# Gated LoRA MLP and LoRA linear in fp32 parts: lo parts of B on VectorE, B loaded chunk by chunk, the front reordered, A_down's factors later

## The chip, the cores and the metric

One core of one Trainium2 chip runs the program. The time is device microseconds of that core for one execution; lower is better. The program runs on five engines: TensorE (PE) multiplies, ScalarE (ACT) and VectorE (DVE) copy, split and combine, GpSimd (POOL) takes a few subtractions, and SyncE (SP) issues all loads and stores.

## What is computed

The reference, cut to what matters. Each of eight sequences of 128 tokens chooses one of sixteen adapters for the first part and one of five for the second.

```python
def lora_add(base, inp, A, B):
    t = jnp.einsum('bri,bni->bnr', A[0][idx], inp)
    return base + jnp.einsum('bor,bnr->bno', B[0][idx], t) * 0.5
gate = lora_add(x @ W_gate.T, x, A_gate, B_gate)      # 512 -> 1376, rank 16
up   = lora_add(x @ W_up.T,   x, A_up,   B_up)
act  = silu(gate) * up
x = x + lora_add(act @ W_down.T, act, A_down, B_down)  # 1376 -> 512, rank 16
x = x + (x @ W.T + (x @ lora_A[label]) @ lora_B_w.T * 0.5)   # 512 -> 512, rank 32
```

## The kernel before

Everything stands transposed: features on the partitions, the 1024 tokens in the free direction. The 1376 inner features are eleven chunks (FC): ten of 128 and chunk 1 of 96, whose free rows carry adapters. fp32 values are multiplied as parts: ScalarE writes the *hi* part (a copy to fp32r), another engine the *lo* part (raw minus hi), and TensorE sums hi*hi, hi*lo and lo*hi. So each operand passes a chain: load, ScalarE, VectorE (or GpSimd), TensorE.

**Front.** Chunks 0, 1 and 2 are multiplied plainly. The adapters' t of x comes from chunk 1's free rows (`t_of_short` on VectorE, `hi_of_t` on ScalarE, `lo_of_t` on VectorE). VectorE also forms four mixes T1 to T4 of blocks of x, which ScalarE and VectorE split.

**Loop.** From chunk 3 on (FIRST_W) one `step(f)` per chunk makes gate and up by seven half products in place of eight (a Winograd scheme). In TensorE's order a step has p5, p6, p2 of the next chunk, p5's adapters, p7, p2's adapters, p1 of the next chunk, p3, its adapters, and the product with A22. ScalarE brings p5 out of PSUM (`keep_p5`) before p5's adapters may be written there; VectorE adds it (`add_kept`), makes the sums of the next chunk's weights (`sums_of`, L715) and splits them. Each chunk's stack of B factors (96 rows: hi, hi again, lo) takes ScalarE's copy of 96 x 1024 (`hi_of_b`, L475) and the lo part on the last 32 rows, which GpSimd makes (`b_lo`, L403, b_ready). B is loaded two chunks at a time into the two slots of `b_raw`, by eight DMAs (one per sequence, L303), as soon as both slots have been split.

**Down.** Ten `down_step(i)` (L942, 18 matmuls) multiply the activations, split into act_hi and act_lo, by W_down, which comes through a ring of two slots; after each stand the products with A_down (L1156), whose factors lie in `a_late`. They are loaded early (L345, after mix_lo_ready 4) and split in the step of chunk 3. B_down goes to the last 32 rows of `b_raw` and is split by L637 on ScalarE and L673 on VectorE. Then come the rest of W_down and the second linear layer (`one`).

The order on each engine is written out by hand. Every engine works through its own queue in order, semaphores join them, and a wait holds back all that stands behind it on that engine. These lines of `step` on ScalarE matter most:

```python
act.wait_ge(gate_up_done, f)
hi_of_b((f + 1) // 2 + 1, 1 - s)
keep_p5(n, s)
act.wait_ge(act_done, f)
```

and on VectorE, after the last chunk:

```python
multiply_second(LAST, FC - 1)
dve.wait_ge(b_down_hi_ready, 1)
lo(down_short_lo[SHORT:P], b_down_raw, down_short_hi[SHORT:P], b_down_ready)
```

## Time and profile before

| what | value |
|---|---|
| three runs | 240.69, 242.23, 242.44 us (median 242.23) |
| the profiled execution | 242.02 us |
| its span in the profile | 240.2 us |
| granted clock of TensorE, mean | 0.986 |
| busy: TensorE, VectorE, ScalarE, GpSimd | 95%, 65%, 45%, 13% of the span |

The span reaches from the first to the last instruction of the profile; the execution's own time is a little longer. Matmuls overlap, so a row's duration (0.39 us for one of 512 columns) is longer than the distance from one start to the next. A gap is best read from start to start.

### The profile page before, as it was taken

To read this page: it belongs to the slowest core of one execution; us is meant where nothing else is said; L and a number is where in the kernel's file an instruction comes from. 1 tells how busy PE (TensorE), PEld (TensorE's weight loads), DVE (VectorE), ACT (ScalarE), POOL (GpSimd) and SP (SyncE) were. 2 spreads that over 40 slices of the span, in tenths; PEclk is the share of its full clock that TensorE was granted. 3 is DMA by queue.
4 is the path that set the end of the run, shared out by engine and by line. 5 is a ranking of instruction groups with operands and counts; after the bars stand their busy time and mean duration, and the time that the engine had idled before them with its cause. 6 is when DMAs were issued, how large, how long until landed. Compare 5 with 4: busy or idle time off the path is not lost.

```text
span 240.2 us, 3156 instructions
## 1 busy us (share of the span) xinstructions
PE 228.2 (95%) x1105; PEld 189.9 (79%) x1105; DVE 155.5 (65%) x217; ACT 109.1 (45%) x165; POOL 31.5 (13%) x17
## 2 busy tenths in 40 slices
PE   7699789996999899999999999999999999999995
PEld 3579778874888688888888888888888888888885
DVE  2589978994799599977876599331126992040264
ACT  5585845683575557466645576221121540020230
POOL 1001900703040303033030000000000300000000
PEclk9999979999799999999999999999999999999999
DMA  4984035334023303512130322466111100000017
GB/s 156 356 258 156 0 90 162 90 96 125 0 87 100 121 0 104 146 56 87 49 108 18 113 89 62 148 233 248 44 48 44 44 0 3 0 0 0 3 59 291
DMA packets 15792, 22.77 MB, mean 95 GB/s; under 512 B 2082, under 2 KB 10178, under 8 KB 15778
## 3 DMA queue, kind: packets, MB, share of 16 engines
q1 hardware_dynamic: 15778, 22.59, 29.1%
q8 instruction: 8, 0.13, 0.2%
q14 instruction: 6, 0.05, 0.1%
HBM read 20.48 MB, written 2.10 MB: 94 GB/s over the span
## 4 chain that ended last, share of the span: by engine, by line
PE 64%; issue 25%; POOL 5%; SPq 2%; DMA 1%; DVE 0%; ACT 0%; POOLq 0%; ACTq 0%
PE psum L942 30%; PE psum L993 21%; POOL b_stacks L403 5%; PE psum L1156 4%; PE psum L1177 2%; PE psum L1225 2%; SPq L303 2%; PE psum L1006 2%; PE psum L952 2%; DMA b_raw<-b_gate_up 1%; PE psum L1240 1%; DVE full L738 0%; ACT full L510 0%; POOL warm L405 0%; DVE full L933 0%
## 5 line engine op out<-in xcount | busy, mean ns | idle before, releaser
L993 PE MATMUL psum<-parts,w_hi 128*128 128x512 f32 x224 | 71.0, 398 | 0.9 <-DVE full L738 0.6
L942 PE MATMUL psum<-parts,w_hi 128*128 128x512 f32 x176 | 47.9, 394 | 1.9 <-DVE parts L673 1.9
L993 PEld LDWEIGHTS psum<-parts,w_hi 128*128 128x128 f32 x224 | 40.6, 192 | 8.7 <-issue 1.8
L993 PE MATMUL psum<-parts,w_lo 128*128 128x512 f32 x112 | 44.3, 395 | 0.0
L403 POOL TENSOR_TENSOR b_stacks<-b_raw,b_stacks 32x1024 fp32r<-32x1024 f32 x11 | 28.9, 2633 | 95.0 <-ACT b_stacks L475 95.0
L942 PEld LDWEIGHTS psum<-parts,w_hi 128*128 128x128 f32 x176 | 33.2, 191 | 9.3 <-ACT w_hi L534 2.3
L673 DVE TENSOR_TENSOR w_lo<-w_raw,w_hi 128x256 fp32r<-128x256 f32 (+4 forms) x45 | 21.9, 509 | 26.4 <-ACT w_hi L613 22.1
L942 PE MATMUL psum<-parts,w_lo 128*128 128x512 f32 x88 | 27.1, 390 | 0.0
L738 DVE TENSOR_TENSOR full<-psum,full 128x512 f32<-128x512 f32 x24 | 16.5, 689 | 14.9 <-PE psum L993 7.5
L993 PEld LDWEIGHTS psum<-parts,w_lo 128*128 128x128 f32 x112 | 21.3, 190 | 4.8
L942 PE MATMUL psum<-early_act,w_hi 128*128 128x512 f32 x88 | 23.7, 391 | 0.0
L673 DVE TENSOR_TENSOR parts<-full,parts 128x1024 fp32r<-128x1024 f32 (+1 forms) x18 | 19.7, 1104 | 5.7 <-ACT parts L493 2.8
L942 PEld LDWEIGHTS psum<-parts,w_lo 128*128 128x128 f32 x88 | 16.5, 188 | 3.5
L942 PEld LDWEIGHTS psum<-early_act,w_hi 128*128 128x128 f32 x88 | 16.2, 188 | 3.4 <-issue 0.3
L613 ACT CAST w_hi<-w_raw 128x384 fp32r<-128x384 f32 x10 | 5.1, 514 | 26.1 <-PE psum L942 21.4
L1006 PEld LDWEIGHTS psum<-t_both,b_stacks 96*128 96x128 f32 x64 | 12.1, 193 | 5.9 <-ACT full L510 3.5
L475 ACT CAST b_stacks<-b_raw 96x1024 fp32r<-96x1024 f32 x11 | 11.4, 1048 | 11.3 <-DMA b_raw<-b_gate_up 8.8
L1006 PE MATMUL psum<-t_both,b_stacks 96*128 96x256 f32 x64 | 13.1, 290 | 2.6 <-ACT full L510 2.6
L715 DVE TENSOR_TENSOR sums<-w_raw 128x256 f32<-128x256 f32 x16 | 14.6, 949 | 0.0
L942 PE MATMUL psum<-early_act,w_lo 128*128 128x512 f32 x44 | 13.6, 389 | 0.0
L982 PE MATMUL psum<-parts,early_act 128*128 128x256 f32 x96 | 12.8, 297 | 0.0
L982 PEld LDWEIGHTS psum<-parts,early_act 128*128 128x128 f32 x96 | 12.6, 206 | 0.1
(103 smaller groups left out, 285.8 us busy)
## 6 DMA issues: line engine op xcount, KB each, us to landing
w_raw<-w_gate_up SPq DMA_DIRECT2D x10, 512.0 KB, 3.4
b_raw<-b_gate_up SPq DMA_DIRECT2D x40, 96.0 KB, 2.3
full<-x_t SPq DMA_DIRECT2D x6, 512.0 KB, 6.0
w_raw<-w_down SPq DMA_DIRECT2D x11, 256.0 KB, 2.9
out_t<-full SPq DMA_DIRECT2D x7, 256.0 KB, 2.3
full<-x_t SPq DMA_DIRECT2D x4, 256.0 KB, 4.0
w_raw<-w_one SPq DMA_DIRECT2D x4, 256.0 KB, 2.7
full<-a_down SPq DMA_DIRECT2D x8, 88.0 KB, 2.1
```

What stands on the lines that cost most here:

```text
L303: sp.dma_start(b_raw[b % 2:STACK:2, 0:chunks, b // 2 * 2 * P:(b // 2 + 1) * 2 * P], b_gate_up[bass.ds(seq[b], 1), bass.ds(pair, 1), :, 0:c ...
L403: nc.gpsimd.tensor_tensor(last, b_raw[2 * GROUP:STACK, slot, :], last.bitcast(F32), ALU.subtract).then_inc(b_ready, 1)
L475: nc.scalar.copy(b_stack[:, slot, :], b_raw[0:STACK, slot, :]).then_inc(b_hi_ready, 1)
L613: nc.scalar.copy(ring_hi[slot][:, 0:H - P], raw[:, 0:H - P]).then_inc(down_hi_ready, 1)
L673: nc.vector.tensor_tensor(out, raw, hi.bitcast(F32), ALU.subtract).then_inc(ready, 1)
L715: nc.vector.tensor_tensor(by_chunk(sum_of(out)), a, b, op).then_inc(sum_ready, 1)
L738: return nc.vector.tensor_tensor(out, bank, out, ALU.add).then_inc(ready, 1)
L942: mm = nc.tensor.matmul(out[:, n, :], w, v[:, n, :], start=first and w is w_h and v is v_h, stop=False)
L982: mm = nc.tensor.matmul(out, w[:, k, g, q, :], v[:, k, tok], start=k == 0 and j == 0 and w is short_hi and v is x_hi, stop=k == HC - 1 and ...
L993: mm = nc.tensor.matmul(out, w, v[k], start=first and k == 0 and w is w_h and v is v_hi, stop=closes and k == 1 and w is w_l, skip_group_c ...
L1006: mm = nc.tensor.matmul(out[:, j * PAIR:(j + 1) * PAIR], b_stack[:, s, (2 * q + g) * P:(2 * q + g + 1) * P], t_stacks[g][:, q * PAIR:(q + ...
L1156: mm = nc.tensor.matmul(t_banks[:, n, :], a, v[0:rows, n, :], start=first and v is act_hi[f], stop=last and v is act_lo[f])
```

## The change

It has four parts.

1. GpSimd's eleven subtractions for B go to VectorE (`lo_of_b`).
2. B is loaded one chunk at a time, each slot with its own semaphore, as soon as that slot has been split: eight DMAs per chunk in place of eight per pair of chunks.
3. VectorE's and ScalarE's first part is reordered. The first adapters' t, the mixes, the sums for chunk 3 and the lo parts of T3 and T4 change places. Chunk 0's activation goes to a row of `full` and is split in the step of chunk 5; chunks 3, 4 and 5 are split in the steps of chunks 6, 7 and 8. In `step` ScalarE takes `keep_p5` ahead of `hi_of_b`. Three banks of PSUM change places (p2, p5, p3).
4. A_down's factors are loaded after the last late lo part, into halves of `w_raw` and `b_raw`, and split behind the last chunk's activation. B_down is loaded after that. W's first two pieces come later as well (`load_one`).

```diff
+        first_act = full[:, 4, :]
+        silu = full[:, 5, :]
-        silu = full[:, 4, :]
-        a_down_raw = full[:, 2:4, :].rearrange("p a b -> p (a b)")[:, 0:SEQS * FC * RANK]
+        a_down_raw = [raw[:, 0:PAIRS_OF_SEQS * FC * RANK] for raw in (w_raw[:, 0, :], b_raw[:, 1, :])]
...
+        split = [1, 2, 0] + list(range(3, FC))
...
-            def load_b(pair, seq, chunks=2):
+            def load_b(pair, c):
                 for b in range(SEQS):
-                    sp.dma_start(b_raw[b % 2:STACK:2, 0:chunks, b // 2 * 2 * P:(b // 2 + 1) * 2 * P],
+                    sp.dma_start(b_raw[b % 2:STACK:2, c, b // 2 * 2 * P:(b // 2 + 1) * 2 * P],
...
             load_gate_up(2, 0)
-            load_b(0, seq)
+            load_b(0, 0)
+            load_b(0, 1)
             sp.wait_ge(short_lo_ready, 6)
             load_gate_up(3, 1)
-            sp.wait_ge(b_ready, 2)
-            load_b(1, seq)
+            sp.wait_ge(b_ready, 1)
+            load_b(1, 0)
             sp.wait_ge(w_lo_ready, PIECES + 1)
             load_gate_up(4, 0)
-            sp.wait_ge(mix_lo_ready, 4)
-            for b in range(SEQS):
-                sp.dma_start(a_down_raw[:, b * FC * RANK:(b + 1) * FC * RANK],
...
+            sp.wait_ge(b_ready, 2)
+            load_b(1, 1)
+            sp.wait_ge(b_ready, 3)
+            load_b(2, 0)
             with sp.Fori(2, PAIRS) as pair:
                 sp.wait_ge(b_ready, 2 * pair)
-                load_b(pair, seq)
+                load_b(pair, 1)
                 sp.wait_ge(late_lo_ready, 4 * pair - 6)
                 load_gate_up(2 * pair + 1, 1)
+                sp.wait_ge(b_ready, 2 * pair + 1)
+                load_b(pair + 1, 0)
...
             sp.wait_ge(late_lo_ready, 2 * (FC - FIRST_W))
-            for k in range(2):
-                load_one(k)
-            sp.wait_ge(b_ready, FC)
+            for b in range(SEQS):
+                sp.dma_start(a_down_raw[b % 2][:, b // 2 * FC * RANK:(b // 2 + 1) * FC * RANK],
+                             a_down[bass.ds(seq[b], 1), :, :].rearrange("i p n -> (i p) n")).then_inc(a_down_loaded, 16)
+            for i in (2, 3):
+                sp.wait_ge(down_lo_ready, i - 1)
+                load_down(order[i], i % 2)
+            sp.wait_ge(a_down_lo_ready, 2)
             for b in range(SEQS):
                 sp.dma_start(b_down_raw[b % 2:GROUP:2, b // 2, :],
...
-            def b_lo(f, slot):
-                pool.wait_ge(b_hi_ready, f + 1)
...
 # ScalarE, step(f)
+                act.wait_ge(act_done, f)
+                keep_p5(n, s)
                 act.wait_ge(gate_up_done, f)
-                hi_of_b((f + 1) // 2 + 1, 1 - s)
-                keep_p5(n, s)
-                act.wait_ge(act_done, f)
-                if FIRST_W < f <= LATE:
-                    hi_of_act(f - 1, halves(act_row(f - 1)))
+                hi_of_b(f + 1)
                 keep_p5_adapted(n, s)
...
+                if f in split_in:
+                    hi_of_act(split_in[f], halves(first_act if f == 5 else act_row(split_in[f])))
...
 # ScalarE, last chunk
             silu_of_c12(LAST, FC - 1)
+            hi_of_a_down(0)
+            hi_of_a_down(1)
             act.wait_ge(b_down_loaded, 16 * SEQS)
             nc.scalar.copy(down_short_hi[SHORT:P], b_down_raw).then_inc(b_down_hi_ready, 1)
-            hi_of_one(0)
-            hi_of_one(1)
             for i in range(2, FC - 1):
...
 # VectorE
+            def lo_of_b(f):
+                dve.wait_ge(b_hi_ready, f + 1)
+                last = b_stack[2 * GROUP:STACK, f % 2, :]
+                lo(last, b_raw[2 * GROUP:STACK, f % 2, :], last, b_ready)
...
 # VectorE, step(f)
                 add_kept(kept[0], up_bank(s), u2_kept)
+                if f == FIRST_W:
+                    lo_of_mix(3, T4)
+                lo_of_b(f + 1)
                 sums_of(n, 1 - s)
-                if FIRST_W < f <= LATE:
-                    lo_of_act(f - 1, halves(act_row(f - 1)))
...
                 c12(n, f, s)
+                if f == FIRST_W:
+                    lo_of_act(2, up_banks(0))
+                if f in split_in:
+                    lo_of_act(split_in[f], halves(first_act if f == 5 else act_row(split_in[f])))
...
 # VectorE, last chunk
             multiply_second(LAST, FC - 1)
+            lo_of_a_down(0)
+            lo_of_a_down(1)
             dve.wait_ge(b_down_hi_ready, 1)
             lo(down_short_lo[SHORT:P], b_down_raw, down_short_hi[SHORT:P], b_down_ready)
-            lo_of_one(0)
-            lo_of_one(1)
...
 # TensorE
+            a_down_after = {2: (0, 2), 3: (3, 4), 4: (5,), 5: (6,), 6: (7, 8), 7: (9, 10)}
             for i in range(1, FC - 3):
                 down_step(i, i % 2)
-                a_down_step(order[i])
+                if i == 2:
+                    pe.wait_ge(a_down_lo_ready, 2)
+                for f in a_down_after.get(i, ()):
+                    pe.wait_ge(act_lo_ready, split.index(f) + 1)
+                    a_down_step(f, first=f == 0)
```

The engines' orders, as the programs issue them. First ScalarE in the step of chunk 3 (b_stacks is the stack of B, full<-psum the copies of p5), before:

```order
L475 CAST b_stacks<-b_raw 96x1024 [waits b_loaded,gate_up_done]
L510 COPY full<-psum 128x512 [waits p5_done]
L514 COPY full<-psum 128x512 [waits p5_adapted,act_done]
L501 CAST w_hi<-sums 128x512 [waits sum_ready]
L518 COPY full<-psum 128x512 [waits p2_adapted]
L505 CAST w_hi<-sums 128x512 [waits sum_ready]
L506 CAST w_hi<-w_raw 128x256
```

and after:

```order
L504 COPY full<-psum 128x512 [waits p5_done,act_done]
L469 CAST b_stacks<-b_raw 96x1024 [waits b_loaded0,gate_up_done]
L508 COPY full<-psum 128x512 [waits p5_adapted]
L495 CAST w_hi<-sums 128x512 [waits sum_ready]
L512 COPY full<-psum 128x512 [waits p2_adapted]
L499 CAST w_hi<-sums 128x512 [waits sum_ready]
L500 CAST w_hi<-w_raw 128x256
```

The copy of p5 (waits p5_done) now stands ahead of the copy of B, and it waits for act_done too.

Then ScalarE behind the last chunk's second silu (w_hi<-w_raw 128x384 and 128x128 are W_down's, b_stacks B_down's), before:

```order
L526 ACTIVATE full<-full 128x512 [waits c12_ready]
L637 CAST b_stacks<-b_raw 32x2048 [waits b_down_loaded]
L621 CAST w_hi<-w_raw 128x512 [waits one_loaded0]
L621 CAST w_hi<-w_raw 128x512 [waits one_loaded1]
L613 CAST w_hi<-w_raw 128x384 [waits down_loaded0,down_step_done]
L614 CAST w_hi<-w_raw 128x128
L493 CAST parts<-full 128x1024 [waits act_done]
```

and after:

```order
L520 ACTIVATE full<-full 128x512 [waits c12_ready]
L595 CAST a_late<-w_raw 128x44x16 [waits a_down_loaded]
L595 CAST a_late<-b_raw 128x44x16 [waits a_down_loaded]
L629 CAST b_stacks<-b_raw 32x2048 [waits b_down_loaded]
L603 CAST w_hi<-w_raw 128x384 [waits down_loaded0,down_step_done]
L604 CAST w_hi<-w_raw 128x128
L487 CAST parts<-full 128x1024 [waits act_done]
```

A_down's two copies (a_late) have come in ahead of B_down's, and the two copies of W (waits one_loaded) are gone from here.

Last, VectorE from the mixes on (full<-full are mixes, t_both is t's lo part, parts the mixes' lo parts), before:

```order
L692 TENSOR_TENSOR full<-full 128x2x512 x2
L692 TENSOR_TENSOR full<-full 128x2x512 [waits mix_ready]
L790 SCALAR_TENSOR_TENSOR sums<-psum,own_sb 32x1024 [waits t_done,own_loaded]
L692 TENSOR_TENSOR full<-full 128x2x512 [waits mix_ready]
L673 TENSOR_TENSOR t_both<-sums,t_both 32x1024 [waits t_hi_ready]
L673 TENSOR_TENSOR parts<-full,parts 128x1024 [waits mix_hi_ready] x2
L790 SCALAR_TENSOR_TENSOR sums<-psum,own_sb 32x1024 [waits t_done]
L673 TENSOR_TENSOR parts<-full,parts 128x1024 [waits mix_hi_ready]
```

and after:

```order
L684 TENSOR_TENSOR full<-full 128x2x512 x2
L665 TENSOR_TENSOR b_stacks<-b_raw,b_stacks 32x1024 [waits b_hi_ready]
L786 SCALAR_TENSOR_TENSOR sums<-psum,own_sb 32x1024 [waits t_done,short_lo_ready,own_loaded]
L665 TENSOR_TENSOR b_stacks<-b_raw,b_stacks 32x1024 [waits b_hi_ready]
L665 TENSOR_TENSOR t_both<-sums,t_both 32x1024 [waits t_hi_ready]
L684 TENSOR_TENSOR full<-full 128x2x512 [waits mix_ready] x2
L786 SCALAR_TENSOR_TENSOR sums<-psum,own_sb 32x1024 [waits t_done]
L665 TENSOR_TENSOR parts<-full,parts 128x1024 [waits mix_hi_ready]
```

Two lo parts of B have come in, and two of the four mixes have gone behind t's first lo part.

## Rows read from the trace of the kernel before

**Rows 1.** Page, busy time: engine, us (share of the span), instructions

```profile
PE 228.2 (95%) x1105; PEld 189.9 (79%) x1105; DVE 155.5 (65%) x217; ACT 109.1 (45%) x165; POOL 31.5 (13%) x17
```

**Rows 2.** Waits of TensorE: who <- whom: us in total, times, longest

```profile
PE psum L1006 <- ACT full L510: 2.6, 2, 1.8
```

**Rows 3.** Windows of 10 us: busy time and count by engine, PEclk, DMA share, GB/s

```profile
30.00:40.00 10.00, 8.80 (x41) 7.82 (x42) 8.54 (x8) 5.58 (x6) 0.03 (x1) 0.83 0.44 132
...
60.00:70.00 10.00, 10.00 (x42) 8.26 (x41) 8.41 (x15) 7.25 (x12) 1.08 (x1) 0.84 0.15 52
```

**Rows 4.** Timeline: start, duration, engine, line, operation, [idle before <- releaser]; 23 to 31 us

```profile
23.21 6.82 POOL L403 TENSOR_TENSOR b_stacks<-b_raw,b_stacks 32x1024 fp32r<-32x1024 f32 x2 [21.94 <-ACT b_stacks L475]
...
27.83 3.27 DVE L673 TENSOR_TENSOR t_both<-sums,t_both 32x1024 fp32r<-32x1024 f32 x1
...
31.20 1.18 PE L961 MATMUL psum<-t_both,b_stacks 96*128 96x256 f32 x8 [2.58 <-issue]
```

**Rows 5.** Timeline of VectorE, three single pieces

```profile
37.25 1.22 DVE L673 TENSOR_TENSOR t_both<-sums,t_both 32x1024 fp32r<-32x1024 f32 x1
...
82.68 1.94 DVE L715 TENSOR_TENSOR sums<-w_raw 128x256 f32<-128x256 f32 x2
...
114.25 0.81 DVE L715 TENSOR_TENSOR sums<-w_raw 128x256 f32<-128x256 f32 x2
```

**Rows 6.** Timeline of TensorE and ScalarE, 55 to 59 us

```profile
55.51 0.39 PE L993 MATMUL psum<-parts,w_lo 128*128 128x512 f32 x1
...
56.17 1.04 ACT L475 CAST b_stacks<-b_raw 96x1024 fp32r<-96x1024 f32 x1 [2.44 <-DMA b_raw<-b_gate_up]
...
57.12 0.57 ACT L510 COPY full<-psum 128x512 f32<-128x512 f32 x1
...
58.56 0.70 PE L993 MATMUL psum<-parts,w_hi 128*128 128x512 f32 x2 [0.32 <-DVE full L738]
```

**Rows 7.** Chain that ended last: start, duration, what, count

```profile
84.53 0.24 PE psum L1006 x2
...
143.75 0.91 PE psum L1156 x4
...
144.66 4.08 PE psum L942 x18
```

**Rows 8.** Timeline of ScalarE and TensorE, 80 to 83 us

```profile
80.51 1.05 ACT L475 CAST b_stacks<-b_raw 96x1024 fp32r<-96x1024 f32 x1 [2.08 <-DMA b_raw<-b_gate_up]
...
80.92 0.39 PE L993 MATMUL psum<-parts,w_lo 128*128 128x512 f32 x1
...
82.91 0.70 PE L993 MATMUL psum<-parts,w_hi 128*128 128x512 f32 x2 [0.32 <-DVE full L738]
```

**Rows 9.** Window of one loop step on VectorE: length, busy, count, PEclk, DMA, GB/s

```profile
82.07:91.69 9.62, 9.58 (x15) 1.00 0.12 40
```

**Rows 10.** Timeline of the DMA queue of SyncE: start, duration of the issues, count

```profile
13.60 5.97 SPq L303 DMA_DIRECT2D b_raw<-b_gate_up  x8
...
114.60 5.42 SPq L303 DMA_DIRECT2D b_raw<-b_gate_up  x8
...
131.48 5.43 SPq L367 DMA_DIRECT2D b_raw<-b_down  x8
```

**Rows 11.** DMA issues: tiles, queue, count, KB each, median us to landing

```profile
b_raw<-b_down SPq DMA_DIRECT2D x8, 32.0 KB, 2.0
```

**Rows 12.** Timeline of ScalarE and VectorE, copies and lo parts around 142 us

```profile
66.36 1.54 ACT L602 CAST a_late<-full 128x704 fp32r<-128x704 f32 x2
...
67.93 1.69 DVE L673 TENSOR_TENSOR a_late<-full,a_late 128x704 fp32r<-128x704 f32 x2
...
141.92 1.91 ACT L637 CAST b_stacks<-b_raw 32x2048 fp32r<-32x2048 f32 x1
...
143.87 2.29 DVE L673 TENSOR_TENSOR t_both<-b_raw,b_stacks 32x2048 fp32r<-32x2048 f32 x1 [0.30 <-ACT b_stacks L637]
...
149.32 0.76 DVE L673 TENSOR_TENSOR w_lo<-w_raw,w_hi 128x384 fp32r<-128x384 f32 x2
```

More of the change, by code:

```diff
@@ L167, in gated_lora_mlp_then_lora_linear @@
         a_one_loaded = sem("a_one_loaded")
-        b_loaded = sem("b_loaded")
+        b_loaded = [sem(f"b_loaded{s}") for s in range(2)]
         b_down_loaded = sem("b_down_loaded")
@@ L368, in _ @@
                              b_down[bass.ds(seq[b], 1), :, :].rearrange("i p n -> (i p) n")).then_inc(b_down_loaded, 16)
-            for i in (2, 3):
-                sp.wait_ge(down_lo_ready, i - 1)
-                load_down(order[i], i % 2)
             label = indices(1, LABELERS)
+            sp.wait_ge(b_ready, FC)
             sp.wait_ge(b_down_ready, 1)
@@ L381, in _ @@
                 if i == LATE:
+                    for k in range(2):
+                        load_one(k)
                     sp.wait_ge(act_lo_ready, FC)
@@ L602, in hi_of_a_down @@
                 nc.scalar.copy(a_down_parts(a_down_hl, 0, s), a_down_loaded_columns(s)).then_inc(a_down_hi_ready, 1)
-            step(FIRST_W)
-            hi_of_a_down(0)
-            hi_of_a_down(1)
-            for f in range(FIRST_W + 1, FC - 1):
+            for f in range(FIRST_W, FC - 1):
                 step(f)
@@ L626, in _ @@
             hi_of_down(1, 16, 1)
+            act.wait_ge(act_done, FC - 1)
             keep_p5(LAST, 0)
-            act.wait_ge(act_done, FC - 1)
             keep_p5_adapted(LAST, 0)
@@ L843, in lo_of_a_down @@
                 lo(a_down_parts(a_down_hl, 1, s), a_down_loaded_columns(s), a_down_parts(a_down_hl, 0, s), a_down_lo_ready)
-            step(FIRST_W)
-            lo_of_a_down(0)
-            lo_of_a_down(1)
-            for f in range(FIRST_W + 1, FC - 1):
+            for f in range(FIRST_W, FC - 1):
                 step(f)
@@ L1040, in p7, with step @@
                 pe.wait_ge(u2_kept, n)
+                pe.wait_ge(mix_lo_ready, 3)
                 seventh(up_bank(s), s, S3, of_mix(mix_hi, T3), of_mix(mix_lo, T3)).then_inc(u3_done, 1)
-            def step(f, s, left):
+            def step(f, s, left, left_before=None):
                 n = f - FIRST_W + 1
+                if left_before is not None:
+                    pe.wait_ge(*left_before)
                 p5(n, s)
@@ L1110, in _ @@
                 gate_up_adapters(2, 0, g, out)
-            pe.wait_ge(act_lo_ready, 2)
+            pe.wait_ge(act_done, 1)
             p2(1, 1)
@@ L1160, in _ @@
             down_step(0, 0, first=True)
-            pe.wait_ge(a_down_lo_ready, 2)
-            a_down_step(0, first=True)
+            a_down_after = {2: (0, 2), 3: (3, 4), 4: (5,), 5: (6,), 6: (7, 8), 7: (9, 10)}
             for i in range(1, FC - 3):
                 down_step(i, i % 2)
-                a_down_step(order[i])
-            pe.wait_ge(act_lo_ready, FC)
-            for i in range(FC - 3, FC - 1):
-                a_down_step(order[i])
+                if i == 2:
+                    pe.wait_ge(a_down_lo_ready, 2)
+                for f in a_down_after.get(i, ()):
+                    pe.wait_ge(act_lo_ready, split.index(f) + 1)
+                    a_down_step(f, first=f == 0)
             a_down_step(1, SHORT, last=True).then_inc(t_done, 1)
```

116 lines of the change are left out of this document (57 added, 59 removed).

## The prediction

> **What bounds the kernel now.** Read first the page's line of busy times: TensorE works 228.2 us of a span of 240.2 [rows 1]. So only three things can move the time: gaps on TensorE, TensorE at a lower clock, and the ends. The profiled execution took 242.02 us, 1.8 us more than its span; the median of the three runs is 242.23 us. I reckon in times of the span and take the sum against 242.02.
>
> Next the waits of TensorE. The longest in the list is at L1006, 2.6 us in two pieces behind a copy of ScalarE [rows 2]; another of 2.6 us, ahead of L961, comes first in time. The windows of ten us then show the granted clock at 0.83 and 0.84 in the two stretches that follow the longest gaps [rows 3]. A share of 0.83 over 10 us is 3.4 us at 1.2 instead of 2.4 GHz, so half of that, 1.7 us, is lost each time.
>
> The first gap is 28.6 to 31.2 us. The adapters of chunks 0 and 1 wait for both pieces of B and for the parts of t. GpSimd is at the two lo parts of B until 30.0 us, and VectorE needs 3.27 us for a lo part of t [rows 4], where the same form alone takes 1.22 us [rows 5].
>
> The second gap is in the step of chunk 3. The last matmul ahead of it starts at 55.51; with 0.23 us from start to start (4.08/18) and 0.24 us of adapters between [rows 7] the next product would begin at 55.98, and it begins at 58.56: 2.58 us late. ScalarE tells why: at 56.17 it copies B after 2.44 us of waiting for its load, and only then, at 57.12, the result of p5 that TensorE's next adapters need [rows 6]. The third gap, in the step of chunk 5, is the same: 80.92 + 0.23 + 0.24 = 81.39 against 82.91, 1.52 us late, behind a copy of B at 80.51 [rows 8]. From there to the end of the last product TensorE doesn't wait.
>
> **The change, part by part.** *Lo parts of B on VectorE.* Eleven operations of GpSimd (32 x 1024) go and eleven come to VectorE, 1.22 us each by the nearest row [rows 5]; the low bound is 1.1 us (its rate when queued without a break), the high bound the 3.27 us of [rows 4]. I take 1.2, as GpSimd is then silent. What comes back: beside a running GpSimd operation the pair of sums takes 1.94 us, without one 0.81 us [rows 5]. So a step of the loop costs VectorE 1.2 - 1.1 = 0.1 us more. In the step from 82.07 to 91.69 us VectorE is busy all of its 9.6 us [rows 9], one lo part of an activation included; a step of TensorE is 42 products at 0.23 and four pairs of adapters at 0.24 [rows 7], 10.6 us. VectorE stays below it: no cost in the steady steps, except where a single link gets tight (below).
>
> *B chunk by chunk.* One issue of a two-chunk load takes 5.97/8 = 0.75 us, one of a single chunk 5.42/8 = 0.68 us [rows 10]. At the start that makes 16 issues, 13.60 to 24.5 us, where 8 ended at 19.6. Landing adds 2.0 us or a little more (the nearest row is that of B_down's loads [rows 11]), so chunk 1 of B is there at 26.7 us. ScalarE copies it in order, so it waits: copy 26.8 to 27.8, T1's hi part to 28.7, t's two copies to 29.7 and 30.8; VectorE splits B until 29.0 and t from 29.8 to 31.0. TensorE starts at 31.1 instead of 31.2. So the first gap keeps its length, with the DMA issues in GpSimd's place, and I let the drop of the clock stand. Both ends: if the copy of B were never waited for, t would be ready about 28.4 and 2.7 + 1.7 us would be won; if each single-chunk issue took the full 0.75, 1.1 us would be lost.
>
> The Trainium skill, "DMA: Bandwidth & Descriptors", section "Anatomy of one DMA", gives a fixed cost of about 2.0 us per DMA that does not shrink with its size. The trace's landing times and issue times agree that half the bytes cost nearly a whole DMA. By that rule halving the loads wins nothing at the start.
>
> *The front reordered.* I carried the queues on by the same durations (0.6 us for 512 columns and 1.05 for 1024 on ScalarE; 0.6 and 1.2 on VectorE). VectorE: T2 and T4 mixed by 33.3; t of the second group 34.8 to 36.0; its lo part at 38.4; sums 40.4 to 42.1; the two multiplications to 44.5; the lo parts of B of chunks 2 and 3 at 46.3 and 47.5. TensorE comes to chunk 2's adapters at 47.0 and chunk 3's at 49.3, so neither waits. p5 of chunk 3 starts at 50.97 against 51.54: 0.57 us won. Then VectorE's own order bites: c11 (51.7), the late parts (52.6), T3's lo part (53.8), chunk 4's front lo part (54.4), while TensorE is ready for p2 of chunk 4 at 53.75. Cost 0.75 us.
>
> *p5's copy ahead of B's on ScalarE.* This removes the second and third gaps: p5's copy runs at about 52.4 us and no longer behind a load. It now waits for the previous step's last multiplication (act_done); behind it stand the copy of B and p5's second copy. In the step of chunk 4 it comes 3.3 us into the step and the sum behind it ends about 4.4 us into it, just where p7 wants it (0.1 us), and B's lo part is ready at 5.9 against 5.8: 0.2 us for both. In later steps VectorE is free 2.3 us into a step and the slack is 0.6 to 0.9 us. The loads of B are ahead: chunk 5's B lands at about 59.4 and is used at 66. So: second gap +2.58, the clock's drop after it +1.71, third gap +1.52, less 0.75 and 0.2, and 0.57 from the front. Won by the last chunk: 5.4 us. The splitting of chunks 0 to 5 moves 1.2 us operations between steps that have room: 0.
>
> *A_down's factors later.* Here something new comes. ScalarE finishes the last chunk's second silu and starts B_down's hi part at 141.92, without waiting for the load [rows 12]. Now two copies of A_down's factors stand between, and B_down's load may be issued only after both lo parts of A_down, since it lands on rows of b_raw that hold half of them. ScalarE is in order: chunk 2's hi part of W_down (i = 2) stands behind the copy that waits for B_down, and VectorE has B_down's lo part ahead of W_down's. In the times of the kernel before:
> - ScalarE's two copies of A_down, 1.54 us [rows 12]: 141.9 to 143.5. VectorE is free at 143.57 (0.30 us ahead of its operation at 143.87) and needs 1.69 us [rows 12]: 145.3.
> - eight issues for B_down, 5.43 us by the same eight issues before [rows 10], and 2.0 us to landing [rows 11]: 152.7.
> - B_down's hi part 1.91, its lo part 2.29, then W_down's two lo pieces 0.76 [rows 12]: 157.7.
> TensorE is through with the second product of the down stage at 144.66 + 4.08 = 148.74 [rows 7], less the 0.91 us of A_down's products, which have moved behind: 147.8. The third product needs down_lo_ready 3. It stands still from 147.8 to 157.7: 9.9 us. Nothing covers it, since A_down's first products come after that product in the queue. The low end is 8.5 us (landings 0.5 earlier and each link 0.1 us shorter), the high end 11.5 (VectorE late by a us and slower landings). What follows is in time: the next W_down chunks wait in w_raw, and B_down's and A_one's loads have 30 us of room.
>
> The clock: gaps of about 2.6 us cost 1.7 us each [rows 3], the third of 1.5 us nothing. A gap of 9.9 us costs at least 1.7; as the drop might already be there when TensorE starts again, the high end is double, 3.4. I take 1.7.
>
> The Trainium skill, "TensorE: Matmul & The Clock Gate", section "The HAM clock gate", says that an idle array goes to 1.2 GHz and returns only after sustained work. By the rows of the two drops the sum holds 1.7 us for this; by the rule the whole first part after the gap would be slow as well, which is the high end.
>
> **Sum.** 242.02 - 5.4 + 9.9 + 1.7 = 248.2 us.
>
> **Rivals.**
> 1. *The new chain hides* (the other side, faster). The third product is ready in time where B_down has landed by 147.8 - 0.76 - 2.29 - 1.91 = 142.8, its last issue ended by 140.8 us. Then the front's gain is all that counts: 242.0 - 5.4 = 236.6. For it speaks that ScalarE waited for no load at this place before [rows 12]; against it that the first issue now comes behind VectorE's split of A_down, at 145.3.
> 2. *VectorE becomes the bound in the loop.* If the operation at its side costs 3.27 us as in [rows 4], a step with a split activation is 9.6 - 1.1 + 3.3 = 11.8 us against 10.6, four such steps: 4.8 us. Against it: no GpSimd operation runs then. Time 253.0.
> 3. *Chunkwise loading doesn't do what it says*: the second gap stays because the load of chunk 4's B is issued only after chunk 2's lo part (46.3), lands at 53.9 and what stands behind it on VectorE is late, so that gap and drop remain. That takes back 2.6 + 1.7 - 0.75 = 3.5 us: 251.7. The order on ScalarE speaks against it.
>
> **How the numbers follow.** Forecast 0.82 (its own range 246 to 250.5), rival 1 0.06, rival 2 0.06, rival 3 0.06. The range 245.5 to 251.8 reaches to rival 3 and holds both ends of the stall and the clock. Leaving out 236.6 and 253, it leaves about 0.15 outside. A measurement of this kernel tells about 1% from no change. Faster by over 1% is rival 1, 0.06; within 1% (under 244.7) only a forecast with every term at its good end, 0.02; slower 0.92.
>
> **What would show it.** In the profile after: a gap of TensorE of 8.5 to 11.5 us ahead of the third product of the down stage, released by VectorE's lo part of w_lo, with ScalarE waiting for the load of B_down; a drop of the clock behind it; a first gap near 29 us still there, now with ScalarE waiting for B's second load; no gap behind a copy of p5; pairs of sums at 0.8 us; the last chunk's p5 about 5.4 us earlier than before. It is wrong if the down stage runs without a gap, or if TensorE waits in every step of the loop for VectorE.

## The result, and the profile after

| kernel | runs | median us | range us |
|---|---|---|---|
| before | 4 | 242.08 | 240.69 to 242.44 |
| after | 4 | 249.93 | 249.31 to 251.01 |

The changed kernel is slower: the ratio is 1.034, with an interval of 1.028 to 1.040. Any of these kernels now and then runs some per cent slower at a lower granted clock, and the ratios in this document leave such executions out. The changed kernel's profiled execution took 249.46 us, 7.44 us more than the one of before (242.02), with a span of 247.5 us and a mean granted clock of 0.971.

The page's line of busy times of the changed kernel (engine, us, share of the span, instructions), beside [rows 1]:

```profile
PE 228.9 (92%) x1105; PEld 190.4 (77%) x1105; DVE 157.8 (64%) x228; ACT 108.3 (44%) x165; POOL 2.6 (1%) x6
```

TensorE has the same work and the same busy time within 0.7 us. GpSimd is as good as empty. The span grew by 7.3 us, so all but 0.7 us of the growth is idle time of TensorE. The list of its waits (who <- whom: us in total, times, longest) says which:

```profile
PE psum L949 <- DVE w_lo L665: 9.4, 1, 9.4
...
PE psum L968 <- ACT t_both L475: 1.2, 1, 1.2
PE psum L1000 <- DVE w_lo L665: 0.9, 1, 0.9
PE psum L1000 <- DVE early_act L665: 0.8, 1, 0.8
```

The wait behind a copy of ScalarE of [rows 2] is gone. One wait of 9.4 us has come, and two small ones. The timeline of TensorE (start, duration, operation, [idle before <- releaser]) shows where the large one lies:

```profile
141.78 0.61 PE L949 MATMUL psum<-early_act,w_lo 128*128 128x512 f32 x2
151.78 1.65 PE L949 MATMUL psum<-early_act,w_hi 128*128 128x512 f32 x3 [9.38 <-DVE w_lo L665]
```

The row at 151.78 is the first of the third product of the down stage. The chain that ended last shows what it waited for (start, duration, what):

```profile
138.10 1.62 DVE a_late L665 x2
...
139.88 0.53 SPq L373
...
144.74 1.95 DMA b_raw<-b_down
...
146.72 1.90 ACT b_stacks L629
...
148.65 2.29 DVE t_both L665
...
150.97 0.77 DVE w_lo L665 x2
...
151.78 7.24 PE psum L949 x18
```

Read it from the top: VectorE splits A_down's factors, only then may SyncE issue B_down's eight loads (L373, the eighth begins at 144.74), the last lands after 1.95 us, ScalarE copies it, VectorE splits it, and only behind that come W_down's two lo pieces for which TensorE waits. It is the chain of the prediction, link by link.

The last row holds a second cost. The same eighteen matmuls take 7.24 us here and 4.08 in [rows 7]. The windows of TensorE (stretch, length, busy us and count by engine, PEclk, DMA share, GB/s) give the reason:

```profile
140.00:147.00 7.00, 2.40 (x11) 1.66 (x9) 0.00 (x0) 0.28 (x1) 0.00 (x0) 1.00 0.18 38
147.00:152.00 5.00, 0.22 (x1) 0.22 (x2) 3.32 (x4) 4.83 (x7) 0.00 (x0) 0.57 0.00 0
152.00:157.00 5.00, 5.00 (x12) 3.91 (x13) 2.67 (x4) 0.00 (x0) 0.00 (x0) 0.50 0.52 134
157.00:158.00 1.00, 1.00 (x4) 0.74 (x3) 0.00 (x0) 0.00 (x0) 0.00 (x0) 0.54 1.07 324
```

The granted clock fell inside the gap. A mean of 0.57 over 147 to 152 is 0.7 us at full clock and 4.3 at half, so it fell at about 147.7. It stayed at 0.50, which is 1.2 of 2.4 GHz, until about 157.9 (0.54 over the last of these windows), so the first 6.1 us of the work behind the gap were slow.

The gain stands ahead of all this. The last chunk's p5 began at 131.96 us in the kernel before (the chain that ended last):

```profile
131.96 4.11 PE psum L993 x18
```

and in the changed kernel (the same view) at 126.55, 5.41 us earlier:

```profile
126.55 4.11 PE psum L1000 x18
```

The balance: -5.41 up to here, +9.4 for the gap, +3.16 for the clock (7.24 - 4.08), together 7.15 of the 7.3 us by which the span grew.

### The profile page after: what moved, and what is told of

Its sections match the earlier page's. It is cut to its first block, busy times and chain, and to the rows that moved or that the text cites. A ratio compares the mean times of both kernels' runs of the same rounds, so it can differ in the third digit from the quotient of the medians.

```text
span 247.5 us, 3271 instructions
## 1 busy us (share of the span) xinstructions
PE 228.9 (92%) x1105; PEld 190.4 (77%) x1105; DVE 157.8 (64%) x228; ACT 108.3 (44%) x165; POOL 2.6 (1%) x6
## 4 chain that ended last, share of the span: by engine, by line
PE 73%; DVE 9%; SPq 7%; DMA 4%; ACT 3%; issue 3%; DVEq 0%
PE psum L949 31%; PE psum L1000 26%; PE psum L1168 4%; SPq L305 4%; PE psum L1013 3%; DMA full<-x_t 2%; PE psum L1189 2%; PE psum L1237 2%; DVE parts L665 2%; DVE w_lo L665 2%; SPq L373 2%; PE psum L959 2%; PE psum L968 1%; DVE full L734 1%; DVE t_both L665 1%
## 5 line engine op out<-in xcount | busy, mean ns | idle before, releaser
L949 PE MATMUL psum<-early_act,w_hi 128*128 128x512 f32 x88 | 25.9, 420 | 9.4 <-DVE w_lo L665 9.4
L949 PEld LDWEIGHTS psum<-early_act,w_hi 128*128 128x128 f32 x88 | 17.6, 206 | 13.6 <-DVE w_lo L665 9.8
L665 DVE TENSOR_TENSOR b_stacks<-b_raw,b_stacks 32x1024 fp32r<-32x1024 f32 x11 | 13.3, 1216 | 2.1 <-ACT b_stacks L469 1.9
L949 PE MATMUL psum<-early_act,w_lo 128*128 128x512 f32 x44 | 14.5, 412 | 0.0
L989 PE MATMUL psum<-parts,early_act 128*128 128x256 f32 x96 | 11.8, 283 | 0.0
L989 PEld LDWEIGHTS psum<-parts,early_act 128*128 128x128 f32 x96 | 11.7, 192 | 0.1
L918 DVE TENSOR_TENSOR full<-psum,full 128x1024 f32<-128x1024 f32 x4 | 4.8, 1220 | 10.0 <-PE psum L1189 9.9
```

What stands on the lines that cost most here:

```text
L665: nc.vector.tensor_tensor(out, raw, hi.bitcast(F32), ALU.subtract).then_inc(ready, 1)
L949: mm = nc.tensor.matmul(out[:, n, :], w, v[:, n, :], start=first and w is w_h and v is v_h, stop=False)
L989: mm = nc.tensor.matmul(out, w[:, k, g, q, :], v[:, k, tok], start=k == 0 and j == 0 and w is short_hi and v is x_hi, stop=k == HC - 1 and ...
```

## The experiments

Each median is given with its ratio to the kernel before on the same chip and the interval of that ratio. Unless said otherwise an edit is made to the changed kernel. In the experiment that fills the gap forty matmuls on data that nothing reads are added; all others do the work of the kernel in another order or on another engine.

The runs were made on several chips, and the front of a kernel varies by up to 3 us from one execution to the next. So one stretch is also compared profile by profile, from the start of chunk 2's adapters to the start of the last chunk's p5 adapters (read from each timeline of TensorE). It holds the loop and leaves out the front and the down stage:

| kernel | from | to | loop, us |
|---|---|---|---|
| before | 47.11 | 135.90 | 88.79 |
| after | 45.52 | 130.50 | 84.98 |
| run 1 | 46.99 | 131.92 | 84.93 |
| run 2 | 48.67 | 133.62 | 84.95 |
| run 3 | 47.09 | 132.06 | 84.97 |
| run 4 | 46.63 | 131.88 | 85.25 |
| run 5 | 47.14 | 137.24 | 90.10 |
| run 6 | 48.38 | 138.23 | 89.85 |
| run 7 | 46.92 | 142.66 | 95.74 |
| run 8 | 43.88 | 128.83 | 84.95 |
| run 9 | 43.03 | 126.89 | 83.86 |

The changed kernel and runs 1 to 3 have the same program up to here, and their loops agree within 0.05 us.

### 1. B_down behind two products of the down stage

```diff
 # SyncE: load_down for i = 4 and 5 ahead of A_one's loads
 # ScalarE (VectorE's lo part likewise)
             hi_of_a_down(1)
-            act.wait_ge(b_down_loaded, 16 * SEQS)
-            nc.scalar.copy(down_short_hi[SHORT:P], b_down_raw).then_inc(b_down_hi_ready, 1)
             for i in range(2, FC - 1):
...
+                if i == 3:
+                    act.wait_ge(b_down_loaded, 16 * SEQS)
+                    nc.scalar.copy(down_short_hi[SHORT:P], b_down_raw).then_inc(b_down_hi_ready, 1)
```

> The changed kernel, with B_down's hi and lo parts moved behind W_down's fourth chunk (i = 3) on ScalarE and VectorE, and W_down's loads 4 and 5 issued ahead of the wait for B_down's parts. Theory (the chain through A_down and B_down makes the gap): the gap of 9.2 us ahead of the third product and the 3.2 us that this product takes longer both go; 249.9 - 12.4 = 237.5 us, and no gap over 1 us between the loop and the end. Rival (TensorE waits for W_down's third chunk itself, its load being late): the gap stays, 250 us.

Measured: 239.19 us (237.59 to 241.26, 10 runs), ratio 0.989 (0.985 to 0.994). Timeline of TensorE and ScalarE in this kernel:

```profile
143.23 0.62 PE L954 MATMUL psum<-early_act,w_lo 128*128 128x512 f32 x2
143.68 1.07 PE L954 MATMUL psum<-early_act,w_hi 128*128 128x512 f32 x4
...
172.27 1.20 PE L954 MATMUL psum<-parts,w_hi 128*128 128x512 f32 x4 [0.77 <-DVE w_lo L669]
```

```profile
149.40 1.90 ACT L638 CAST b_stacks<-b_raw 32x2048 fp32r<-32x2048 f32 x1 [3.85 <-DMA b_raw<-b_down]
```

The third product starts at 143.68 right behind the second. ScalarE still stands 3.85 us at B_down's load, and nobody waits for it. So the place of two operations, one in ScalarE's queue and one in VectorE's, made the gap; the loads of W_down's chunks 4 and 5, which this edit also issues earlier, belong to later products. The 10.7 us between the medians answer to the profiles: gap and clock 9.4 + 3.2 = 12.6, less 1.4 us by which the second product ended later in this execution (row 143.23 against 141.78), less a new wait of 0.8 at 172.27, leaves 10.4.

### 2. B_down behind one product

```diff
             for i in range(2, FC - 1):
...
+                if i == 2:
+                    act.wait_ge(b_down_loaded, 16 * SEQS)
```

> The changed kernel, with B_down's parts moved behind the third chunk (i = 2) only, the loads left as they are. Theory: the third product runs at once; the fourth waits for W_down's fourth chunk behind B_down's lo part, about 3.2 us, and the fifth for its load, which is issued behind A_one's, about 3.7 us. Together 6.9 us of gaps in place of 9.2; the time 245.5 to 247.5 us, by whether the clock falls once. Rival (only the third product's wait counts): the gaps are gone and the time is that of the run with B_down behind the fourth chunk, 237.5 us.

Measured: 245.59 us (245.14 to 247.28, 5 runs), ratio 1.016 (1.009 to 1.024). Timeline of TensorE:

```profile
155.87 1.37 PE L951 MATMUL psum<-early_act,w_hi 128*128 128x512 f32 x4 [4.43 <-DVE w_lo L666]
...
164.30 1.20 PE L951 MATMUL psum<-parts,w_hi 128*128 128x512 f32 x4 [0.66 <-DVE w_lo L666]
```

The gap moved to the fourth product and shrank from 9.38 to 4.43 us. The third product (4.08) and the products with A_down behind it (1.84) now run inside the old gap, and B_down's load took 2.91 us to land in this execution and not 1.95: 9.38 - 4.08 - 1.84 + 0.96 = 4.42. The second row is the wait of the fifth product, whose W_down was loaded behind A_one's eight loads: 0.66 us, where 3.7 was expected; for the first 3.2 was. The granted clock fell behind this gap too (0.68 over 156 to 158 us, 0.50 over 158 to 160), 1.7 us more. So the stall followed the two operations to their new place, and one product of room isn't enough.

### 3. The gap filled with matmuls

```diff
             for i in range(1, FC - 3):
+                if i == 2:
+                    for _ in range(40):
+                        nc.tensor.matmul(psum[:, 5, :], warm[:, 0:P], warm[:, :], start=True, stop=True)
                 down_step(i, i % 2)
```

> The changed kernel, with 40 matmuls on the warm-up tile (bf16, 512 columns, a bank that nobody reads) in TensorE's queue ahead of the third product of the down stage. At 0.22 us each they fill 8.7 us of the gap of 9.2. Theory (the third product takes 7.2 us in place of 4.1 because the clock is at its low level): it takes 4.1 us again, the clock stays at 1.0, and the time is 249.9 - 3.0 = 246.9 us. Rival (the product is slow for another reason, as the weights' loads or what VectorE and the DMAs do beside it): it stays at 7 us and the time at 249.9 or above.

Measured: 248.34 us (247.42 to 249.55, 4 runs), ratio 1.027 (1.019 to 1.036). Timeline of TensorE, then the third product in the chain:

```profile
144.03 8.58 PE L1177 MATMUL psum<-warm 128*128 128x512 bf16 x39
153.86 1.20 PE L949 MATMUL psum<-early_act,w_hi 128*128 128x512 f32 x4 [1.25 <-DVE w_lo L665]
```

```profile
153.86 4.39 PE psum L949 x18
```

The third product took 4.39 us and not 7.24: 2.85 us came from the clock, and it is had back where TensorE is kept busy. Between the medians only 1.6 us show. The profile tells the part that is missing: from the last chunk's p5 to the end of the third product it is 30.1 us here (128.11 to 158.25) and 32.5 in the changed kernel (126.55 to 159.02), 2.3 us less; but that p5 itself began 1.6 us later, which is spread of the front (below). The clock is a real term and the smaller one.

### 4. The copy of B first again, in the changed kernel

```diff
-                act.wait_ge(act_done, f)
-                keep_p5(n, s)
                 act.wait_ge(gate_up_done, f)
                 hi_of_b(f + 1)
+                act.wait_ge(act_done, f)
+                keep_p5(n, s)
```

> The changed kernel, with ScalarE's copy of B ahead of the copy of p5 again in each step; B is still loaded chunk by chunk. Theory as in the prediction (the order on ScalarE removed the two gaps): the gap in the step of chunk 3 comes back, 2.6 us and the clock's 1.7, 253 to 254 us. Rival (the earlier load of B removed them): the copy of chunk 4's B starts at about 52.5 us, p5's copy ends at 54.1, and TensorE wants it at 54.7: no gap, 249.9 to 250.4 us.

Measured: 250.58 us (250.16 to 250.91, 4 runs), ratio 1.037 (1.029 to 1.045); 0.65 us over the changed kernel. Timeline of ScalarE and of TensorE:

```profile
53.39 1.04 ACT L469 CAST b_stacks<-b_raw 96x1024 fp32r<-96x1024 f32 x1 [1.16 <-DMA b_raw<-b_gate_up]
54.34 0.58 ACT L504 COPY full<-psum 128x512 f32<-128x512 f32 x1
```

```profile
58.08 0.50 PE L1013 MATMUL psum<-t_both,b_stacks 96*128 96x256 f32 x2 [0.44 <-DVE b_stacks L665]
```

The prediction's reason falls here. With the old order the gaps of [rows 6] and [rows 8] don't come back. The load of chunk 4's B is there at 53.4, not at 56.2 as in [rows 6], and the copy of p5 behind it is early enough. This order costs the wait of 0.44 us shown, 0.27 us of the loop's length; the intervals of the two ratios overlap.

### 5. The copy of p5 first, in the kernel before

```diff
+                act.wait_ge(act_done, f)
+                keep_p5(n, s)
                 act.wait_ge(gate_up_done, f)
                 hi_of_b((f + 1) // 2 + 1, 1 - s)
-                keep_p5(n, s)
-                act.wait_ge(act_done, f)
```

> The kernel before, with ScalarE's copy of p5 ahead of the copy of B in each step, and nothing else. Theory as in the prediction (the order on ScalarE holds p5's copy back): both gaps go, 242.1 - 2.6 - 1.5 - 1.7 = 236.3 us. Rival (the late load of B is the cause): chunk 4's B still lands at 56.1, GpSimd's lo part ends at 59.6, and the gap moves to the adapters of p2 at 57.4: 2.2 us in place of 2.6, the clock's drop stays, 241 to 242 us.

Measured: 243.01 us (241.32 to 244.68, 4 runs), ratio 1.005 (0.999 to 1.011): no gain. Timeline of ScalarE and of TensorE:

```profile
53.65 0.57 ACT L510 COPY full<-psum 128x512 f32<-128x512 f32 x1
56.23 1.06 ACT L475 CAST b_stacks<-b_raw 96x1024 fp32r<-96x1024 f32 x1 [2.01 <-DMA b_raw<-b_gate_up]
```

```profile
59.77 0.50 PE L1006 MATMUL psum<-t_both,b_stacks 96*128 96x256 f32 x2 [2.21 <-POOL b_stacks L403]
```

The copy of p5 runs at 53.65, as wanted, and the gap moved 1.2 us on, to the products that use B, with the same drop of the clock (0.83 over 60 to 70 us). Two more gaps of this kind stand at 84.27 (1.41 us) and 106.83 (1.08 us), and the loop became 1.3 us longer. With run 4 this settles it: the order on ScalarE alone neither makes the gain nor is needed for it. The late load of B was the cause. The issues of chunk 4's B (with chunk 5's, in one load or right behind), in the DMA queue's timeline of the kernel before, of the changed kernel and of run 7 (below), where GpSimd makes the lo parts:

```profile
48.48 5.80 SPq L303 DMA_DIRECT2D b_raw<-b_gate_up  x8
```

```profile
45.39 11.20 SPq L305 DMA_DIRECT2D b_raw<-b_gate_up  x16
```

```profile
44.86 11.20 SPq L305 DMA_DIRECT2D b_raw<-b_gate_up  x16
```

In the kernel before, GpSimd had split chunk 2's B at 44.88, and the load waited for chunk 3's as well, until 48.24. Loading chunk by chunk starts it 3.1 us earlier with VectorE's lo parts, and 3.6 with GpSimd's in run 7. Chunk 6's B, which made the third gap, is issued from 57.52 on in place of 72.10.

### 6. The lo parts of B on GpSimd again

```diff
+            for f in range(FC):
+                pool.wait_ge(b_hi_ready, f + 1)
+                last = b_stack[2 * GROUP:STACK, f % 2, :]
+                nc.gpsimd.tensor_tensor(last, b_raw[2 * GROUP:STACK, f % 2, :], last.bitcast(F32), ALU.subtract).then_inc(b_ready, 1)
...
-                lo_of_b(f + 1)
                 sums_of(n, 1 - s)
```

> The changed kernel, with the lo parts of B on GpSimd again at their old duration of 2.4 us. Theory (moving them to VectorE costs and gives nearly nothing, as it gives back the sums' 1.1 us): within 1 us of the changed kernel, 249 to 251 us; pairs of sums at 1.9 us again; the first gap begins as before behind GpSimd. Rival (VectorE is the tight engine in the loop and gains from being relieved): more than 1 us faster, under 249. Second rival (GpSimd's slower part holds p2's adapters back in each step): over 252.

Measured: 256.5 us (254.97 to 257.24, 4 runs), ratio 1.060 (1.055 to 1.065), 6.6 us over the changed kernel. Timeline of the step at 91 us, GpSimd, VectorE and TensorE:

```profile
91.53 2.59 POOL L409 TENSOR_TENSOR b_stacks<-b_raw,b_stacks 32x1024 fp32r<-32x1024 f32 x1 [9.52 <-ACT b_stacks L473]
...
91.82 3.04 DVE L715 TENSOR_TENSOR sums<-w_raw,sums 128x256 f32<-128x256 f32 x2
...
94.17 0.51 PE L1013 MATMUL psum<-t_both,b_stacks 96*128 96x256 f32 x2 [1.23 <-POOL b_stacks L409]
```

In this order GpSimd's result comes too late for p2's adapters in four steps, from this one on: 3.6 us together, and the loop is 4.9 us longer than the changed kernel's. The rest of the 6.6 us isn't shown to be GpSimd's. Chunk 2's adapters began at 48.38 here and at 45.52 there, but with the changed kernel's own front they began anywhere up to 48.67 (run 2). The pair of sums takes 3.04 us where it takes 0.88 alone.

### 7. The same, with the copy of B first

```diff
 # run 6, and
-                act.wait_ge(act_done, f)
-                keep_p5(n, s)
                 act.wait_ge(gate_up_done, f)
                 hi_of_b(f + 1)
+                act.wait_ge(act_done, f)
+                keep_p5(n, s)
```

> The changed kernel, with the lo parts of B on GpSimd and ScalarE's copy of B ahead of the copy of p5, B loaded chunk by chunk. With GpSimd alone, and p5's copy first, the time was 256.5 us: p2's adapters waited 0.8 to 1.2 us for GpSimd in every step. Theory (VectorE is needed only because the copy of B now stands behind p5's copy): with the copy of B first GpSimd is ready 3.5 us into a step, 2.3 us ahead of p2's adapters, and the waits in the loop go; 250 to 252 us. Rival (GpSimd's operation itself, at VectorE's cost, makes the loss): 255 to 257 us.

Measured: 259.51 us (257.78 to 260.96, 4 runs), ratio 1.078 (1.068 to 1.088). I had thought that GpSimd's operation came late because B's copy had been put behind p5's. With B's copy first it got worse: the loop is 10.8 us longer than the changed kernel's. Timeline of all engines:

```profile
52.42 1.04 ACT L473 CAST b_stacks<-b_raw 96x1024 fp32r<-96x1024 f32 x1
53.37 0.58 ACT L508 COPY full<-psum 128x512 f32<-128x512 f32 x1
53.55 2.57 POOL L409 TENSOR_TENSOR b_stacks<-b_raw,b_stacks 32x1024 fp32r<-32x1024 f32 x1 [5.91 <-ACT b_stacks L473]
53.84 2.83 DVE L669 TENSOR_TENSOR w_lo<-w_raw,w_hi 128x512 fp32r<-128x512 f32 x1
...
56.81 1.19 PE L1000 MATMUL psum<-parts,w_hi 128*128 128x512 f32 x2 [3.04 <-DVE w_lo L669]
...
91.57 2.38 POOL L409 TENSOR_TENSOR b_stacks<-b_raw,b_stacks 32x1024 fp32r<-32x1024 f32 x1 [8.19 <-ACT b_stacks L473]
...
91.88 2.62 DVE L753 TENSOR_TENSOR full<-full 128x512 f32<-128x512 f32 x1
...
94.53 0.59 ACT L508 COPY full<-psum 128x512 f32<-128x512 f32 x1 [3.04 <-DVE full L753]
...
95.17 0.51 PE L1013 MATMUL psum<-t_both,b_stacks 96*128 96x256 f32 x2 [0.74 <-ACT full L508]
```

The first two rows tell the loading by chunks from the change of engine: with the lo parts on GpSimd and B's copy first, chunk 4's B is copied at 52.42 without a wait for its load, and p5 right behind it. So the second gap needs neither VectorE nor the new order to go; the loading by chunks is enough. What comes in its place is GpSimd's operation at 53.55: VectorE's lo part beside it lasts 2.83 us where the same form takes 0.68, TensorE waits 3.04 us for it, and the granted clock is 0.81 and 0.85 in the windows of 50 to 60 and 60 to 70 us.

In the later step GpSimd's operation (91.57) now begins ahead of p5's copy (94.53), where in run 6 it came after it (91.53, the copy at 89.92). So it stands beside another operation of VectorE, a multiplication of 0.69 us that lasts 2.62. It ends at 94.50, 0.55 us behind the end of GpSimd's (93.95), as if it had hardly begun before that. The copy of p5 waits for that multiplication, and TensorE for the copy. The lo part of W ends 0.55 us behind GpSimd's too (56.67 against 56.12). So in these rows VectorE isn't slowed in proportion beside GpSimd; it stands, and the time lost depends on who waits for the operation that is hit.

The Trainium skill, "SBUF — State Buffer", section "Who interferes with whom", says that a VectorE instruction with both inputs in SBUF contends with a GpSimd instruction that reads SBUF, and that the later one is blocked outright. The three rows of VectorE, here and in run 6, are of that kind, and the end times agree.

### 8. Run 1, and the first two chunks of B loaded together

```diff
-            load_b(0, 0)
-            load_b(0, 1)
+            for b in range(SEQS):
+                sp.dma_start(b_raw[b % 2:STACK:2, 0:2, b // 2 * 2 * P:(b // 2 + 1) * 2 * P],
+                             b_gate_up[bass.ds(seq[b], 1), bass.ds(0, 1), :, 0:2, :]
+                             .rearrange("i f p c n -> (i f p) c n")).then_inc(b_loaded[0], 16)
```

> The kernel with B_down behind the fourth chunk of W_down, and the first two chunks of B loaded together by eight DMAs as in the kernel before. Theory (the sixteen issues make the first gap in the changed kernel): both pieces of B are there at 22 us, the parts of t are ready at about 28.2 and the gap at 29 us is gone. The loop starts up to 2.5 us earlier; of this the wait for chunk 2's split activation ahead of the fifth chunk may keep a part. 1 to 3 us faster than with B_down moved alone, 234.5 to 236.5 us. Rival (t's chain through the mixes on VectorE and ScalarE sets the gap): no difference.

Measured: 235.06 us (234.4 to 235.91, 4 runs), ratio 0.972 (0.968 to 0.977), 4.1 us under run 1. In the changed kernel ScalarE's timeline had said at the first gap:

```profile
26.88 1.05 ACT L469 CAST b_stacks<-b_raw 96x1024 fp32r<-96x1024 f32 x1 [4.95 <-DMA b_raw<-b_gate_up]
```

In this kernel TensorE's timeline reads without a gap there:

```profile
23.83 5.92 PE L996 MATMUL psum<-parts,early_act 128*128 128x256 f32 x48
29.59 1.12 PE L975 MATMUL psum<-t_both,b_stacks 96*128 96x256 f32 x8
```

and the mean clock of its profile is 1.00. Run 1's profile had 2.47 us of gap here and 0.83 of the clock in the window of 30 to 40 us, 1.7 us by the reckoning of [rows 3]: 4.2 together, in one pair of profiles; the loop is the same (84.95). Loading chunk by chunk is right in the loop and wrong at the start, where sixteen issues stand between TensorE and its first adapters. In the front of the loop two waits for VectorE are left, 0.90 us behind w_lo and 0.87 behind early_act.

### 9. Run 8, and two swaps on VectorE

```diff
             lo_of_late(0, 1)
-            lo_of_mix(2, T3)
             lo_of_front(2, 0)
+            lo_of_mix(2, T3)
...
                 c11(n + 1, f + 1, 1 - s)
-                lo_of_late(n, 1 - s)
-                c12(n, f, s)
                 if f == FIRST_W:
                     lo_of_act(2, up_banks(0))
+                lo_of_late(n, 1 - s)
+                c12(n, f, s)
```

> The kernel with B_down behind the fourth chunk and the first two chunks of B loaded together (235.1 us), with two swaps on VectorE: chunk 4's front lo part ahead of T3's, and the lo part of chunk 2's activation behind the second c11 in the step of chunk 3, ahead of the late parts. Theory (these two make the two gaps left in the front, 0.9 us ahead of p2 of chunk 4 and 0.87 us ahead of chunk 4's p5, 1.1 to 1.3 us each from start to start): 235.1 - 2.2 = 232.9 us. Rival (what is moved back is wanted next: T3's part by p7, the late parts by p7 of chunk 4): the gaps move, 234.5 to 235.5 us.

Measured: 233.55 us (233.06 to 234.28, 4 runs), ratio 0.973 (0.966 to 0.980) to the kernel before on its chip. The median is 1.5 us under run 8's, but the kernel before was faster on this chip too, and the two ratios (0.973 and 0.972) are the same. What the swaps are worth is read from the profiles: 1.1 us of the loop. Both waits of 0.9 us are gone and one has come, in TensorE's timeline:

```profile
53.67 0.51 PE L1020 MATMUL psum<-t_both,b_stacks 96*128 96x256 f32 x2 [0.70 <-DVE b_stacks L671]
```

Runs 8 and 9 are faster than the kernel before by 2.7%. They hold the change itself, without B_down's place and without the sixteen issues at the start.

## Why the prediction was right, and where not

*The result* (248.2 forecast, 249.93 measured, 249.46 in the profiled execution) is that of the forecast's case: the chain through B_down costs more than the front brings. In the down stage the gap was 0.5 us shorter than forecast and the clock's drop 1.5 us dearer, which makes 0.9 to 1.0 of the 1.3 us by which the profiled execution lies above the forecast.

*The gap of 9.9 us* was 9.4. Reckoned with the 5.4 us of the front, TensorE was to be ready at 142.4 and was (151.78 - 9.38 = 142.40); VectorE's split of A_down was to end at 139.9 and ended at 139.7. The step that missed is "eight issues, 5.43 us, and 2.0 us to landing": the landing counts from the start of the last issue and not from its end. From 139.74 to 146.69 it is 6.95 us, not 7.43. Run 1 shows that the gap goes with this place, run 2 that it moves with B_down.

*The clock's drop at 1.7 us* was mis-sized: it measured 3.16. The term was taken from gaps of 2.6 us [rows 3]. In the gap of 9.4 us the clock had already been low for 4.1 us when TensorE started, and stayed low for 6.1 us more. The prediction had this as its high end, 3.4. The Trainium skill, "TensorE: Matmul & The Clock Gate", section "The HAM clock gate", which the prediction cites, says that an idle array's clock drops and comes back only after sustained work; here that reading was the nearer one. Run 3 shows the term by itself, 2.85 us.

*The 5.4 us of the front and the loop* came as 5.41, and that the two agree is luck. Up to p5 of chunk 3 the change won 2.04 us (51.54 to 49.50) where 0.57 was forecast; from there to the last p5 it won 3.37 where 4.86 was:

- The first gap was forecast to stay, TensorE starting at 31.1, with ScalarE's second copy of B at 26.8. That held: 31.17 and 26.88. Its length was 1.2 us and no longer 2.6, since TensorE came later to it, and no drop of the clock followed, which the prediction let stand; in this execution the drop had come earlier (last section). TensorE so came to p5 of chunk 3 at 49.50 and not at 50.97. A gain by the new front itself isn't shown: in the profiles of runs 1 to 4, which have the same front, chunk 2's adapters began at 46.6 to 48.7, and at 47.11 in the kernel before.
- TensorE then lost more than the 0.75 us named. At chunk 4's front lo part it stood 0.90 us, as named. At 62.22 it stood 0.83 us again, for a wait that the prediction doesn't have: p5 of chunk 4 takes the PSUM banks of chunk 2's activation, whose lo part now comes late. The timeline of VectorE has it right ahead:

```profile
60.95 1.22 DVE L665 TENSOR_TENSOR early_act<-psum,early_act 128x1024 fp32r<-128x1024 f32 x1
```

  So "the splitting of chunks 0 to 5 moves 1.2 us operations between steps that have room: 0" was wrong for the one that frees a bank. Run 9 takes this wait and the other away, and the loop is 1.1 us shorter.
- The 4.1 us of the second and third gaps were rightly said to go, and for a wrong reason. The prediction put them down to p5's copy standing ahead of B's. Run 4 undid that order and the gaps stayed away; run 5 made that order alone and the time was lost as before, a little further on. What removed them is that B is there earlier, and that is the work of the loading by chunks: in run 7 it is as early with the lo parts on GpSimd.
- The first miss, 1.5 us to the good, and the later ones, 1.5 us to the bad, cancel.

*B chunk by chunk at the start* was said to win nothing, and the first adapters began at 31.17 us against 31.20. The term stands on the issue times, 0.75 and 0.68 us [rows 10]. The section "Anatomy of one DMA" of the Trainium skill's "DMA: Bandwidth & Descriptors", which the prediction cites beside it, describes DMAs issued through GpSimd, and here SyncE issues them.

*The lo parts of B on VectorE* at no cost: right in the steady steps. From chunk 4's p5 on TensorE waits for VectorE nowhere in the loop, and the pair of sums is back at 0.76 us, as its timeline shows:

```profile
67.36 0.76 DVE L711 TENSOR_TENSOR sums<-w_raw 128x256 f32<-128x256 f32 x2
```

In the step of chunk 3 it isn't free. There the chain that ended last runs through VectorE from 49.77 to 62.17, to the wait of 0.83 us, and B's lo part is a link of it:

```profile
54.89 1.22 DVE b_stacks L665
```

And "0.1 us per step" reads as if the engine didn't matter. Runs 6 and 7 say that GpSimd would make the loop 4.9 or 10.8 us longer. The prediction counted the time that VectorE spends, and not the wait of TensorE at the end of the link.

*The rivals.* The chain didn't hide (rival 1): run 1 is what that case looks like, at 239.2. VectorE as the bound (rival 2) didn't come: no wait for it from chunk 4's p5 on. Rival 3, that loading by chunks doesn't do its work, is refuted, and the sentence "the order on ScalarE speaks against it" was the wrong witness; the load itself, there at 52.49 in the changed kernel, is the right one. The 2.7 + 1.7 us that the prediction gave as won "if the copy of B were never waited for" are there to be won: run 8 won 4.1.

## What to carry to other kernels

Where an engine works in order, a wait for a load may stand only behind everything that others need sooner: moving two operations behind two products of TensorE, and two loads with them, won back 10.7 us for one new wait of 0.8. When a gap closes after two edits in one place, undo each alone before giving one the credit; a gap that moved 1.2 us on (run 5) looks in the code like one that is cured. The same loading pattern can be right in the loop, where the slot comes free early, and wrong at the start, where sixteen issues stood ahead of the first use.

## What the runs showed of the hardware

- A GpSimd operation of 2.4 to 2.6 us stopped a VectorE operation with two SBUF inputs for nearly its whole length: 0.69 us became 2.62, 0.68 became 2.83, a pair of 0.88 became 3.04. The 3.27 us of t's lo part in [rows 4] are the same: it ended 1.1 us after GpSimd's operation, and alone it takes 1.22 [rows 5].
- The clock after a long gap, in the changed kernel's profile: it fell from 2.4 to 1.2 GHz 5.3 us into an idle stretch of 9.4 us and rose again 6.1 us into the work, so that a product of 4.08 us took 7.24.
- After short gaps the drop isn't the same in each execution. Both kernels have a gap of 1.9 us ahead of 10 us. In the changed kernel's profile the clock fell behind it, and in that of before it didn't (there the window of 10 to 20 us has 1.00). A window of the changed kernel:

```profile
11.40:14.40 3.00, 3.00 (x8) 2.30 (x7) 2.76 (x3) 2.41 (x3) 0.00 (x0) 0.50 1.09 313
```

  The first gap behind it (near 30 us) varied from 1.1 to 3.0 us over the profiles of the changed kernel and of runs 1 to 4, which have the same front, and in run 3 one of 3.0 us had no drop at all. Differences of 1 to 3 us between single profiles of this front are such spread. What decides it isn't settled here.
